# Last stage of a gated attention and expert kernel: 47 routed steps, part of the shared up product between the last steps, inner layers in four places, biases first in each output bank

**Trace summary.** The page is one execution under the profiler, slowest core; times in us unless marked ns, Lnnn a source line. Parts: engine busy times, 40 slices in busy tenths (PEclk is TensorE's granted clock), DMA queues, the critical chain, the costliest instruction groups (busy, mean ns, idle before and its releaser), DMA issues. The chain is left out here.

```text
span 1368.9 us, 20912 instructions
## 1 busy us (share of the span) xinstructions
PE 1263.1 (92%) x7801; PEld 810.0 (59%) x7802; DVE 734.0 (54%) x1202; ACT 498.6 (36%) x1365; POOL 94.3 (7%) x104
## 2 busy tenths in 40 slices
PE   5989979879869899999999999999999898999997
PEld 1444644545546677666667767676654344777743
DVE  5968996898987335343433444343344384222237
ACT  4434314312322245434353535344342310444420
POOL 0000000000000000000000000000000001566510
PEclk9999999999999999999999999999999999999999
DMA  7412134035240520000000000000000852445555
GB/s 273 106 54 88 52 83 110 28 64 126 88 95 2 108 103 1 12 13 12 12 13 13 1 24 1 24 1 23 1 1 1 316 229 92 154 166 164 169 216 206
DMA packets 51189, 111.14 MB, mean 81 GB/s; under 512 B 6048, under 2 KB 26912, under 8 KB 49696
## 3 DMA queue, kind: packets, MB, share of 16 engines
q1 hardware_dynamic: 28000, 57.52, 14.0%
q10 hardware_dynamic: 15424, 27.27, 5.8%
q0 software_dynamic: 7680, 25.17, 5.5%
HBM read 69.96 MB, written 31.59 MB: 74 GB/s over the span
## 5 line engine op out<-in xcount | busy, mean ns | idle before, releaser
L1145 DVE TENSOR_REDUCE m_in<-o_ps 128x2 f32<-128x256 f32 x128 | 54.2, 423 | 271.3 <-PE o_ps L871 271.0
L854 PE MATMUL s_ps<-m_o,m_s 128*128 128x512 f32 x384 | 174.3, 593 | 1.9 <-DVE m_s L1140 1.9
L842 PE MATMUL s_ps<-m_qk 128*128 128x256 f32 x768 | 174.1, 380 | 0.2
L573 ACT ACTIVATE m_in<-o_ps,m_in 128x128 f32<-128x128 f32 x256 | 91.8, 363 | 185.6 <-DVE m_in L1145 184.9
L842 PEld LDWEIGHTS s_ps<-m_qk 128*128 128x128 f32 x768 | 142.5, 190 | 20.8 <-issue 2.1
L997 DVE TENSOR_TENSOR m_prod<-m_qk 128x2048 f32<-128x2048 f32 x64 | 142.3, 2285 | 18.3 <-PE s_ps L734 13.0
L1011 DVE TENSOR_TENSOR m_prod<-m_s,m_v 128x2048 f32<-128x2048 f32 x64 | 142.3, 2285 | 12.6 <-PE o_ps L751 8.4
L751 PE MATMUL o_ps<-m_prod,ident 64*64 64x256 f32 x2048 | 123.4, 396 | 20.1 <-issue 11.0
L751 PEld LDWEIGHTS o_ps<-m_prod,ident 64*64 64x64 f32 x2048 | 80.8, 140 | 61.9 <-issue 20.2
L854 PEld LDWEIGHTS s_ps<-m_o,m_s 128*128 128x128 f32 x384 | 68.5, 190 | 67.9 <-issue 65.0
L871 PEld LDWEIGHTS o_ps<-m_s,m_prod 96*128 96x128 f32 x512 | 73.3, 191 | 35.0 <-issue 31.3
(11 more groups left out here) (262 smaller groups left out, 1833.5 us busy)
## 6 DMA issues: line engine op xcount, KB each, us to landing
wr<-in_w_routed ACTq DMA_DIRECT2D x4, 3072.0 KB, 21.8
wr<-z_rows SPq DMA_DIRECT2D x8, 1024.0 KB, 12.0
m_o<-m_o SPq DMA_DIRECT2D x20, 256.0 KB, 5.8
m_v<-padded SPq DMA_DIRECT2D x8, 544.0 KB, 6.9
padded<-m_in SPq DMA_DIRECT2D x16, 264.0 KB, 2.8
m_in<-in_ctx ACTq DMA_DIRECT2D x16, 256.0 KB, 2.9
m_in<-in_ctx_t ACTq DMA_DIRECT2D x16, 256.0 KB, 2.7
out<-X SPq DMA_DIRECT2D x8, 512.0 KB, 3.5
```

The source lines that it names most:

```text
L573: nc.scalar.activation(probs[:, u % 3, g2, :], sc_ps[u % 2][:, g2 * P:(g2 + 1) * P], ACT.Exp, bias=npeak[:, u % 3, g2:g2 + 1], accum_out=s ...
L842: last = nc.tensor.matmul(ps[:, j * 2 * P:(j + 1) * 2 * P], wq_sb[:, c, k * P:(k + 1) * P], ht[:, n % 2, c, :], start=(c == 0), stop=(c == ...
L854: last = nc.tensor.matmul(ps[:, :], ot[:, t % 2 * HC + k // G, k % G, :], wo_sb[:, k, :], start=(k == 0), stop=(k == HC * G - 1))
L1145: V.tensor_reduce(npeak[:, u % 3, :], sc_ps[u % 2][:, 0:2 * P].rearrange("p (g s) -> p g s", g=2), AX_X, ALU.max, negate=True).then_inc(pe ...
```

**Starting point.**

| what | before |
| --- | --- |
| median of 3 runs | 1375.3 us (1371.61 to 1375.34) |
| the profiled execution | 1370.76 us, span 1368.9 us |
| TensorE busy | 1263.1 us, 92% of the span |
| VectorE busy | 734.0 us, 54% |
| ScalarE busy | 498.6 us, 36% |
| stretch 1170 to 1311 us (routed steps) | TensorE 141.0, VectorE 32.28, ScalarE 66.31 us busy of 141 |
| stretch 1340 to 1355 us | TensorE 13.57, VectorE 14.20 us busy of 15 |
| stretch 1355 to 1369 us | TensorE 8.07, VectorE 6.89 us busy of 14 |

**Task.**

```python
def step(y, p):
    w1, b1, w2, b2, w3, b3, ge = p
    h = jax.nn.silu(xt @ w1 + b1) * (xt @ w2 + b2)
    return (y + ge[:, None] * (h @ w3 + b3), None)
y, _ = jax.lax.scan(step, jnp.zeros_like(xt), (ew1, eb1, ew2, eb2, ew3, eb3, gate.T))
z = jax.nn.silu(xt @ sw1 + sb1) * (xt @ sw2 + sb2) @ sw3 + sb3
return (y + z).reshape(shape)
...
x = x + jnp.tanh(g_ffn[1]) * _L1_ffn_ref(_layernorm(x, axis=-1), ...)
```

**Patch.**

- The stage runs 47 steps in place of 48 (`USED_TILES`), on every engine; the store waits follow.
- TensorE issues the first half of the shared up product (`up_half(0, 0)`) before the last step but one of its program, which has a transpose of the inner rows and a down product, and the second half before the last down product.
- The inner rows of the shared expert (`h_of`) have four places in place of two, two of them in the place of `xgt`; the transposed gates have two places, and both are made early, in two of the output banks.
- The product of gates and biases opens each output bank, and the down products follow and close it; for the second quarter the down products with the first half of the inner width come before those with the second.
- TensorE's order is up 0, up 1, gates, up 2, biases, down 0, up 3, biases, down 1. VectorE takes `hidden(2)` and two more `combine` before `add(0)`, and `hidden(3)` after twelve tiles.
- The last four tiles of `X` are stored one by one (256 KB each), in place of two by two.

```diff
@@ -60,6 +60,7 @@


 MAX_TILES = (2 * BATCH * TOK + E1 * (P - 1)) // P // 2 * 2 + 2
+USED_TILES = (2 * BATCH * TOK + E1 * (P - 1)) // P
 ROW_PARTS = (("router_b", E1), ("router_bias", E1), ("order", E1), ("order_g", EGROUPS), ("steps", E1),
              ("upto", E1 * E1), ("tile", MAX_TILES), ("lane", P))
 ROWS = sum(n for _, n in ROW_PARTS)
@@ -1628,16 +1629,17 @@
         DEEP = 4
         b3_sb, w_sb = consts[-2:]
         w12_sb = w_sb[:, :, 0:W3].rearrange("p s (c k n) -> p s c k n", c=CH, k=2)
-        act_sb, h_two = xg[:, 0:2, :], xg[:, 2:4, :]
-        gt = sb("gt5", [P, P])
         xgt = sb("xgt", [P, 2, CH, P])
+        act_sb = xg[:, 0:2, :]
+        h_of = [xg[:, 2, :], xg[:, 3, :]] + [xgt[:, k].rearrange("p c t -> p (c t)") for k in range(2)]
         up_sb, silu_sb, h_sb = sb("up_sb", [P, 2, 2 * INTER]), sb("silu_sb", [P, 2, INTER]), sb("h5_sb", [P, 2, INTER])
         ht_sb = sb("ht5_sb", [P, 2, P])
+        gt = [sb("gt5", [P, P])[:, :], h_sb[:, 0, :]]
         y_sb = sb("y_sb", [P, 4, DIM])
         z = wr[:].rearrange("p e n -> p (e n)")[:, 0:2 * TILES * DIM].rearrange("p (k t d) -> p k t d", k=2, t=TILES)
         t_ps, u_ps, ht_ps, y_ps = banks("t5_ps"), banks("u5_ps"), banks("ht5_ps"), banks("y5_ps")
         ab, y = t_ps + u_ps, ht_ps + y_ps
-        gt_ps = ab[2][:, 0:P]
+        gt_ps = [y[2][:, 0:P], y[3][:, 0:P]]
         gates_turned, gt_ready = sem("gates5_turned"), sem("gt5_ready")
         s_up, s_silu, s_hidden, s_down, s_added = sem("s_up"), sem("s_silu"), sem("s_hidden"), sem("s_down"), sem("s_added")
         turned, xgt_ready, up_done, biased, silu_done = sem("turned5"), sem("xgt_ready"), sem("up5_done"), sem("biased"), sem("silu5")
@@ -1647,37 +1649,37 @@
         combined, stored = sem("combined"), sem("stored")
         block = stack.enter_context(nc.Block())

-        def in_steps(engine, step):
+        def in_steps(engine, step, last=3):


             for i in range(8):
                 step(i, i)
-            with engine.Fori(2, MAX_TILES // 4) as r:
+            with engine.Fori(2, USED_TILES // 4) as r:
                 for j in range(4):
                     step(r * 4 + j, 8 + j)
-            for i in range(MAX_TILES, MAX_TILES + 3):
+            for i in range(USED_TILES // 4 * 4, USED_TILES + last):
                 step(i, i)

         @block.sync
         def _(sp):
             for s in range(4):
-                sp.wait_ge(y_out[s], 16 * (MAX_TILES // 4))
-            sp.wait_ge(down_done, MAX_TILES)
+                sp.wait_ge(y_out[s], 16 * ((USED_TILES + 3 - s) // 4))
+            sp.wait_ge(down_done, USED_TILES)
             parts = z_rows[0:2 * TILES * P].rearrange("(k p t) d -> p k t d", k=2, p=P)
             for j in range(TILES // 2):
                 sp.dma_start(z[:, :, 2 * j:2 * j + 2, :], parts[:, :, 2 * j:2 * j + 2, :]).then_inc(z_in[j], 16)
-            for j in range(TILES // 2):
-                if j < TILES // 2 - 2:
-                    sp.wait_ge(combined, 4 * j + 4)
-                else:
-                    sp.wait_ge(s_added, 8 - 2 * (TILES // 2 - 1 - j))
+            for j in range(TILES // 2 - 2):
+                sp.wait_ge(combined, 4 * j + 4)
                 sp.dma_start(out[:, 2 * j:2 * j + 2, :], X[:, 2 * j:2 * j + 2, :]).then_inc(stored, 16)
-            sp.wait_ge(stored, 16 * (TILES // 2))
+            for n in range(TILES - 4, TILES):
+                sp.wait_ge(s_added, 8 + n - (TILES - 1))
+                sp.dma_start(out[:, n, :], X[:, n, :]).then_inc(stored, 16)
+            sp.wait_ge(stored, 16 * (TILES // 2 + 2))

         @block.gpsimd
         def _(pool):
-            for j in range(MAX_TILES + 4):
-                if j + DEEP < MAX_TILES:
+            for j in range(USED_TILES + 4):
+                if j + DEEP < USED_TILES:
                     i = j + DEEP
                     pool.wait_ge(turned, j + 1)
                     nc.gpsimd.indirect_dma_start(xg[:, i % DEEP, :], None, xn_rows,
...
@@ -1727,14 +1729,14 @@

             def take_gates(q):
                 act.wait_ge(gates_turned, q + 1)
-                if q >= 1:
-                    act.wait_ge(s_down, 4 * q)
-                nc.scalar.copy(gt[:, :], gt_ps).then_inc(gt_ready, 1)
-
-            for q in range(2):
-                silu(2 * q)
-                silu(2 * q + 1)
-                take_gates(q)
+                nc.scalar.copy(gt[q], gt_ps[q]).then_inc(gt_ready, 1)
+
+            silu(0)
+            silu(1)
+            take_gates(0)
+            take_gates(1)
+            silu(2)
+            silu(3)

         @block.tensor
         def _(pe):
...
@@ -1777,41 +1779,64 @@
                     nc.tensor.matmul(y_ps[m % 2][:, :], ht_sb[:, m % 2, :], wr[:, bass.ds(e, 1), W3:B1],
                                      start=True, stop=True).then_inc(down_done, 1)

-            in_steps(pe, step)
-            pe.wait_ge(xgt_ready, MAX_TILES)
-            pe.wait_ge(biased, MAX_TILES)
-            pe.wait_ge(ht_ready, MAX_TILES)
-            pe.wait_ge(y_ready, MAX_TILES)
-            for q in range(2):
-                for s in range(SHARED):
-                    k = 2 * q + s
-                    if k >= 2:
-                        pe.wait_ge(s_hidden, k - 1)
-                    for half in range(2):
-                        for c in range(CH):
-                            last = nc.tensor.matmul(ab[2 * s + half][:, :], w12_sb[:, s, c, half, :], xt[:, 2 + q, c, :],
-                                                    start=(c == 0), stop=(c == CH - 1))
-                        last.then_inc(s_up, 1)
-                pe.wait_ge(s_hidden, 2 * q + 2)
-                nc.tensor.transpose(gt_ps, gates[:, 8 + 4 * q:12 + 4 * q, :].rearrange("p t e -> p (t e)"), ident[:, :])\
+            def up_half(k, half):
+                for c in range(CH):
+                    last = nc.tensor.matmul(ab[2 * (k % 2) + half][:, :], w12_sb[:, k % 2, c, half, :], xt[:, 2 + k // 2, c, :],
+                                            start=(c == 0), stop=(c == CH - 1))
+                last.then_inc(s_up, 1)
+
+            def turn_gates(q):
+                nc.tensor.transpose(gt_ps[q], gates[:, 8 + 4 * q:12 + 4 * q, :].rearrange("p t e -> p (t e)"), ident[:, :])\
                   .then_inc(gates_turned, 1)
+
+            def add_biases(q):
+                pe.wait_ge(gt_ready, 2)
                 for j in range(4):
                     if q >= 1:
                         pe.wait_ge(s_added, j + 1)
-                    for s in range(SHARED):
-                        nc.tensor.matmul(y[j][:, :], h_two[:, s, j * P:(j + 1) * P], w_sb[:, s, W3:B1],
-                                         start=(s == 0), stop=False)
-                pe.wait_ge(gt_ready, q + 1)
-                for j in range(4):
                     rows = slice(32 * j, 32 * j + 32)
-                    nc.tensor.matmul(y[j][:, :], gt[rows, :], b3_sb[rows, :], start=False, stop=True).then_inc(s_down, 1)
+                    nc.tensor.matmul(y[j][:, :], gt[q][rows, :], b3_sb[rows, :], start=True, stop=False)
+
+            def down(q, s, j):
+                return nc.tensor.matmul(y[j][:, :], h_of[2 * q + s][:, j * P:(j + 1) * P], w_sb[:, s, W3:B1],
+                                        start=False, stop=(s == 1))
+
+            in_steps(pe, step, 1)
+            pe.wait_ge(xgt_ready, USED_TILES)
+            up_half(0, 0)
+            step(USED_TILES + 1, USED_TILES + 1)
+            up_half(0, 1)
+            step(USED_TILES + 2, USED_TILES + 2)
+            pe.wait_ge(biased, USED_TILES)
+            up_half(1, 0)
+            up_half(1, 1)
+            pe.wait_ge(y_ready, USED_TILES)
+            for q in range(2):
+                turn_gates(q)
+            pe.wait_ge(s_hidden, 1)
+            up_half(2, 0)
+            up_half(2, 1)
+            add_biases(0)
+            pe.wait_ge(s_hidden, 2)
+            for j in range(4):
+                down(0, 0, j)
+                down(0, 1, j).then_inc(s_down, 1)
+            up_half(3, 0)
+            up_half(3, 1)
+            add_biases(1)
+            pe.wait_ge(s_hidden, 3)
+            for j in range(4):
+                down(1, 0, j)
+            pe.wait_ge(s_hidden, 4)
+            for j in range(4):
+                down(1, 1, j).then_inc(s_down, 1)

         @block.vector
         def _(dve):
             dve.wait_ge(b_here, 16)

             def step(i, n):
-                if n >= MAX_TILES:
+                if n >= USED_TILES:
                     return
                 e = dve.value_load(te[0:1, bass.ds(i, 1)], min_val=0, max_val=E1 - 1)
                 if n >= 2:
@@ -1839,9 +1864,7 @@
             def hidden(k):
                 dve.wait_ge(s_silu, k + 1)
                 dve.wait_ge(s_up, 2 * k + 2)
-                if k >= 2:
-                    dve.wait_ge(s_down, 4)
-                nc.vector.scalar_tensor_tensor(h_two[:, k % 2, :], ab[2 * (k % 2) + 1][:, :], w_sb[:, k % 2, B2:B2 + 1],
```

(18 more changed lines are left out.)

**Estimate beforehand.** Before, VectorE and TensorE share the limit behind the steps; after, VectorE sets the end. Its sum, -8.1 + 2.3 = -5.8 us, with 0.5 us of new waits against smaller stores, was said to give 1369.8 us, range 1366.0 to 1374.5.

**After the run.** The edit hardly moved the run time (-0.49%).

| | before | after |
| --- | --- | --- |
| median of ten runs each, side by side | 1373.7 us (1370.5 to 1377.4) | 1367.0 us (1365.6 to 1368.7) |
| ratio | | 0.9951, 95% interval 0.9939 to 0.9963 |
| the profiled execution | 1370.76 us, span 1368.9 us | 1368.59 us, span 1366.8 us |
| first routed up product starts | 1163.0 us | 1167.6 us |
| stretch from there to the end of the span | 205.9 us | 199.2 us |

The account below looks back on a forecast made before the run.

Parts of the forecast that it names:

- VectorE's waits: From VectorE's first sum on reloaded rows to its last addition: its three waits for TensorE, 8.1 us in all, should vanish.
- TensorE's end: Behind the routed steps: TensorE gains about 8 us, ends its last down product near 1355 us, no longer sets the end.
- The late start: Last copy to y_sb, behind 7.10 us of shared halves: 2.3 us later; scatter, reload and VectorE's first sum as much later.
- The small terms: On VectorE's path to the end: some 0.5 us of small new waits against about as much won by smaller last stores.
- The other side: Late reload and stores, or late inner rows, leave 5 to 6 us of waits: near 1377 us; slower by over 0.3%: 0.05.

**Why the prediction was right, and where its terms were off.**

**What happened.** The kernel went from 1373.7 to 1367.0 us (ratio 0.9951, 0.9939 to 0.9963). Two causes of similar size add up. One routed step less takes 3.1 us: with 47 steps alone the kernel took 1370.1 us beside 1373.4, and from the first routed up product to the end 202.8 us in place of 205.9. The rest of the change takes 3.6 us more, since VectorE, which sets the end of the kernel, no longer waits for TensorE while it sums the reloaded rows: three waits of 2.4, 2.0 and 3.7 us before, none after, paid for with sums that start 2.0 us later than before where the dropped step alone would have them 3.1 us earlier. With 48 steps and all else of the change the same stretch took 202.3 us, 3.6 us under the kernel before.

**VectorE's waits.** The first step of the prediction was that its three waits, 8.1 us in all, vanish, since TensorE has the inner rows' inputs and the banks ready ahead of it. They vanished: from its first sum to the end of its last addition VectorE took 32.91 us in place of 41.12, 8.2 us less, and TensorE ended its last product 1.9 us ahead of it.

**TensorE's end.** The prediction had TensorE gain about 8 us, end near 1355 us of the trace before, and no longer set the end. From the first routed up product to the end of its last one TensorE took 200.1 us before and 192.0 us after, 8.1 us less, and it had no gap left in the last steps and behind them.

**The late start.** The prediction took the last copy of routed rows, and with it VectorE's first sum, 2.3 us later than before, as the last down product stands behind two halves of a shared product. The copy came 2.4 us later and the first sum 2.0 us. The 0.4 us between lie in the scatter: before, the last one started 0.66 us after its copy, just behind another scatter, and after 0.28 us. The idle time that the prediction set against the halves, about 2 us, is 1.66 us in the trace before (0.33, 0.56 and 0.77 us), the last of it behind the last down product, and the two halves cost 6.9 us in place of 7.1 (the instruction behind each half starts 3.44 and 3.43 us after it). These errors are small and partly cancel.

**The small terms.** The prediction set 0.5 us of new waits against as much won by the smaller last stores. The stores gave 0.46 us (3.02 us from the last addition to the end before, 2.56 after); no new wait appeared. The new waits are the term that was mis-sized, and with the 0.3 us of the late start they make most of the difference between the 5.8 us forecast and 6.7 measured in the traces. The predicted time of 1369.8 us was 2.8 us high, and 1.9 us of that is no error in the mechanism: the kernel before, 1375.3 us in three runs, took 1373.7 us in ten, and the forecast sum does not come out, as 1375.3 less 5.8 is 1369.5 and not 1369.8 us.

**What the prediction left open.** It counted the early start of TensorE and the end of its gaps as one gain, and the runs part them. It is the order of TensorE's work, with what allows it, that gives the time, and not the shared product between the last steps. With that product put back behind the steps and all else of the change kept, the stretch was 198.0 us, 1.2 us less than with the change as it is (199.2), and the kernel took 1364.5 us: VectorE began 5.2 us earlier and got only 4.0 us of delay back. Its waits for TensorE were then 3.5 us, beside 8.0 us with 47 steps alone: the order and what allows it take away 4.5 us of waiting, and the other 3.5 us are gone after the change because VectorE comes 5.2 us later and TensorE ends 1.4 us earlier (192.0 against 193.4 us into the stretch). With the product between the steps and nothing else but 47 steps, the kernel took 1376.9 us (ratio 1.0022), 5.3 us more in the stretch than with 47 steps alone, 2.7 us of it while TensorE worked at a lower granted clock behind an idle time (last section). So the measured gain is -3.1 us for the step, -4.8 us for order, places, early gates and stores (202.8 to 198.0), and +1.2 us for the work between the steps. Of the 4.8 us, 0.5 us lie behind the last addition, where the stores are smaller. The last term, 1.2 us, is read from two traces; the ratios of the two kernels have overlapping intervals (0.9924 to 0.9951 and 0.9939 to 0.9963).

**Parts of the 4.8 us.** With two places for the inner rows and VectorE's old order the stretch was 1.2 us longer (200.4); with the biases closing the banks it was unchanged (199.2). Those two were taken from the kernel that has the work between the steps, so they are not parts of the 4.8 us in a strict sum. TensorE's order and the early gates were not run apart from each other, and that what is left belongs to them is argued only.

**The other side.** The prediction's strongest way to a slower kernel, a reload or inner rows that hold VectorE tile by tile, did not come: after the first reload VectorE waited for no load.

**What to carry to other kernels.**

Filling an engine's idle time pays only if that engine sets the end; here the filler delayed the last down product, on which a scatter, a reload and all of the final sums hung, some 8 us of latency and 33 us of work. Put the last link of such a chain first and the free work behind it, which by two traces was worth 1.2 us here, and look for the gain in the order in which one engine makes what the other will ask for next. Where the stages ahead of a change vary by several microseconds from run to run, read the gain from a point in the trace just ahead of the change.

**What the runs showed of the hardware.**

In the kernel before with 47 steps and the halves of the shared product between the last steps, but nothing else of the change, TensorE stood idle for 5.77 us and then worked at half its clock. Windows of that kernel (the stretch and its length, the busy time of TensorE, its weight loads, VectorE, ScalarE and GpSimd with their instructions, the granted clock, the DMA share and GB/s):

```profile
1321.00:1328.00 7.00, 7.00 (x17) 2.85 (x15) 0.75 (x1) 1.86 (x3) 0.96 (x1) 1.00 0.35 109
1328.00:1334.00 6.00, 0.26 (x1) 0.00 (x0) 3.69 (x6) 0.00 (x0) 0.00 (x0) 0.91 1.03 416
1334.00:1337.00 3.00, 2.96 (x5) 1.42 (x6) 2.83 (x4) 0.27 (x1) 0.00 (x0) 0.50 1.02 419
...
1338.00:1341.00 3.00, 3.00 (x6) 1.23 (x6) 2.21 (x3) 0.00 (x0) 0.00 (x0) 0.71 1.03 422
1341.00:1345.00 4.00, 4.00 (x16) 1.33 (x14) 0.00 (x0) 0.00 (x0) 0.00 (x0) 1.00 1.02 418
```

The granted clock is 1.00 (2.4 GHz) up to the idle stretch, 0.50 (1.2 GHz) when the work begins again at 1334 us, and 1.00 again before 1341 us. The eight instructions of the first two banks took 6.31 us, most of it at the low level, and the next eight 3.59 us at the high one (the first eight took 3.60 us with 47 steps alone), so by this one trace that idle time cost 2.7 us more after it was over. In the kernel with 47 steps alone TensorE idled 0.92 us at the same place, and its clock stayed at 1.00:

```profile
1328.00:1329.00 1.00, 0.23 (x2) 0.23 (x3) 1.00 (x2) 0.00 (x0) 0.00 (x0) 1.00 1.02 418
1329.00:1332.00 3.00, 3.00 (x9) 1.32 (x9) 2.72 (x5) 0.27 (x1) 0.00 (x0) 1.00 1.03 422
```

The Trainium skill, page "TensorE: Matmul & The Clock Gate", section "Part 1: The HAM clock gate (the "warmup" mystery)", says that the full clock is not a boost: in its words, "the default state is throttled, and activity releases the throttle". The trace agrees: 0.50 after the idle time and 1.00 after renewed work. VectorE's wait behind that work was 4.79 us in place of the 1.97 us with 47 steps alone, 2.8 us more. So the 2.7 us are most of the 3.1 us by which the early start in the old order cost more than forecast (5.3 us and not 2.2).
